# A four-layer attention and mixture-of-experts kernel: TensorE's start freed from the tokens, and the tokens' transfer in two pieces

## What was changed

TensorE no longer waits for the tokens ahead of its first instruction. ScalarE issues two transfers instead of one: first the tokens of tile A (columns 0 to 127 of `small`, 64 KB), then the tokens of tile B with the identity (128 KB), each with its own semaphore. VectorE's first statistics wait for the piece of their own tile, and TensorE waits for the second piece ahead of the first transposes, which read the identity.

```diff
--- before.py
+++ after.py
@@ -196,9 +196,9 @@
         def keys(buf, t, rows_=P):
             return buf[0:rows_, t * KC:(t + 1) * KC]
 
-        (in_x, in_first, in_second, in_rest, in_rows, in_mask0, in_mask3, in_f0, in_l1k, in_l1q,
+        (in_x, in_x2, in_first, in_second, in_rest, in_rows, in_mask0, in_mask3, in_f0, in_l1k, in_l1q,
          in_l1v, in_l1o, in_l3) = sems(*["in_" + n for n in (
-             "x", "first", "second", "rest", "rows", "mask0", "mask3", "f0", "l1k", "l1q",
+             "x", "x2", "first", "second", "rest", "rows", "mask0", "mask3", "f0", "l1k", "l1q",
              "l1v", "l1o", "l3")])
         PARTS = 2
         in_f1 = [sem(f"in_f1_{i}") for i in range(PARTS)]
@@ -261,6 +261,8 @@
 
         def norm_pe(pe, n, t):
             pe.wait_ge(xn_ready[t], n + 1)
+            if n == 0:
+                pe.wait_ge(in_x2, 16)
             if n == 2:
                 pe.wait_ge(consts_ready, 5)
             pe.transpose(side[t][3][:, 0:P], norm_dst(n, t), ident).then_inc(xnT_psum[t], 1)
@@ -355,7 +357,7 @@
             def dve(s, dve, ch):
                 t, k = s.t, s.k
                 if k == 0:
-                    dve.wait_ge(in_x, 16)
+                    dve.wait_ge((in_x, in_x2)[t], 16)
                     norm_stats_dve(dve, ch, 0, t)
                     ch.after()
                     dve.tensor_scalar(tok(xn, t), tok(x_res, t), mv[:, t, 0:1], None, ALU.subtract).then_inc(xn_ready[t], 1)
@@ -1747,7 +1749,8 @@
 
         @block.scalar
         def _(act):
-            act.dma_start(small[:, 0:N_X], small_d[:, 0:N_X]).then_inc(in_x, 16)
+            act.dma_start(small[:, 0:P], small_d[:, 0:P]).then_inc(in_x, 16)
+            act.dma_start(small[:, P:N_X], small_d[:, P:N_X]).then_inc(in_x2, 16)
 
             def all_act(name):
                 for stage in streams[name]:
@@ -1757,8 +1760,6 @@
 
         @block.tensor
         def _(pe):
-            pe.wait_ge(in_x, 16)
-
             def all_pe(name):
                 for stage in streams[name]:
                     yield from stage.pe(pe)
```

## The computation

```python
x = x + L0_xattn(layernorm(x), ctx, mask0)      # one head, keys are the context times W
x = x + L0_ffn(layernorm(x))                    # 8 experts, top 1, GELU, 128 hidden
x = x + L1_xattn(layernorm(x), ctx, ctx)        # 16 heads of 64, keys and values from ctx
x = x + L1_ffn(layernorm(x))                    # 8 experts, top 2, GELU, 512 hidden, then a layer norm
x = x + L2_xattn(layernorm(x), ctx, ctx)        # one head
x = x + L2_ffn(layernorm(x))                    # low rank, tanh GELU
x = x + L3_xattn(ctx, layernorm(x), mask3)      # 8 heads over context and latents
x = x + L3_ffn(layernorm(x))                    # self-attention, then 8 experts, top 1, ReLU, 512 hidden
```

## The kernel as it stood

| What | Value |
|---|---|
| time, median of 3 runs | 185.01 us (184.77 to 185.41) |
| profiled execution, its own time | 185.11 us |
| span of the slowest core in the profile | 183.2 us |
| span and mean granted TensorE clock, core 3 | 183.2 us, 0.980 |
| core 6 | 183.2 us, 0.981 |
| core 1 | 182.6 us, 0.981 |
| core 7 | 182.6 us, 0.991 |
| core 4 | 181.9 us, 0.991 |
| core 0 | 181.3 us, 1.000 |
| cores 5 and 2 | 180.5 and 180.3 us, 1.000 |
| TensorE products busy, core 3 | 162.0 us (88% of the span) |
| ScalarE, VectorE busy, core 3 | 107.4 us, 105.5 us |
| the tokens' transfer (192 KB), issue to landing | 3.9 us |
| the four layer-1 blocks (512 KB each), issue to landing, median | 13.9 us |

### Profiler output for the unedited kernel

One profiled execution on the slowest core, in us unless ns is written; L12 is line 12 of the kernel. 1 busy time (PEld: TensorE's weight loads), 2 busy tenths in 40 slices (PEclk: granted clock), 3 DMA queues, 4 the chain that ended last, 5 costly groups with the idle time before them and its releaser, 6 DMA issues.

```text
span 183.2 us, 3785 instructions; the slowest of 8 cores (180.3 to 183.2 us)
## 1 busy us (share of the span) xinstructions
PE 162.0 (88%) x1380; PEld 143.4 (78%) x1380; DVE 105.5 (58%) x345; ACT 107.4 (59%) x333; POOL 29.2 (16%) x72
## 2 busy tenths in 40 slices
PE   0998897899889999999788799999779699999994
PEld 0977775678669999999675689788464579999994
DVE  0557498598798456122778745566798864221222
ACT  3065336686698636757645537683286956767570
POOL 1601003012335031000223110013211122000000
PEclk9999999999999999999999999999975999999999
DMA  5999999979920000000000000000000000000000
GB/s 144 256 235 253 285 342 345 353 268 330 390 100 4 0 2 4 0 0 4 0 0 5 0 0 0 5 0 2 4 0 0 0 4 0 4 2 0 0 4 29
DMA packets 2754, 15.44 MB, mean 84 GB/s; under 512 B 432, under 2 KB 1200, under 8 KB 1840
## 3 DMA queue, kind: packets, MB, share of 16 engines
q1 hardware_dynamic: 2592, 15.01, 25.6%
q10 hardware_dynamic: 144, 0.20, 0.3%
HBM read 15.07 MB, written 0.13 MB: 83 GB/s over the span
## 4 chain that ended last, share of the span: by engine, by line
PE 72%; DVE 10%; DMA 8%; ACT 4%; issue 2%; SPq 1%; POOL 1%; DVEq 0%
PE psum L496 17%; PE psum L482 16%; DMA l_w<-in_l 8%; PE psum L901 3%; PE psum L1188 3%; PE psum L1394 2%; PE psum L1210 2%; PE psum L1237 2%; PE psum L733 2%; PE psum L889 2%; PE psum L723 2%; PE psum L1403 1%; PE psum L895 1%; DVE small L568 1%; PE psum L266 1%
## 5 line engine op out<-in xcount | busy, mean ns | idle before, releaser
L555 ACT ACTIVATE ebuf<-psum,small 128x128 f32<-128x128 f32 x144 | 40.4, 380 | 15.8 <-PE psum L482 15.8
L496 PE MATMUL psum<-f_w,ebuf 128*128 128x128 f32 x288 | 37.9, 276 | 0.9 <-ACT cwT L541 0.9
L482 PE MATMUL psum<-xnT,f_w 128*128 128x128 f32 x288 | 37.4, 277 | 0.0
L496 PEld LDWEIGHTS psum<-f_w,ebuf 128*128 128x128 f32 x288 | 34.8, 192 | 1.5 <-issue 1.5
L482 PEld LDWEIGHTS psum<-xnT,f_w 128*128 128x128 f32 x288 | 34.6, 192 | 0.3 <-issue 0.2
L568 DVE SCALAR_TENSOR_TENSOR small<-psum,cw,small 128x128 f32<-128x128 f32 x32 | 11.0, 350 | 14.7 <-PE psum L496 14.0
L252 POOL TENSOR_TENSOR rstd<-ve,mhalf 128x1 f32<-128x1 f32 x18 | 9.9, 549 | 59.8 <-DVE ve L238 48.5
L568 DVE SCALAR_TENSOR_TENSOR moe<-psum,cw,moe 128x128 f32<-128x128 f32 x16 | 5.4, 350 | 9.7 <-PE psum L496 9.5
L396 PE MATMUL psum<-once 128*128 128x128 f32 x34 | 6.3, 341 | 4.7 <-DMA small<-in_small 4.7
L396 PEld LDWEIGHTS psum<-once 128*128 128x128 f32 x34 | 5.6, 249 | 4.7 <-DMA small<-in_small 4.7
L266 PE MATMUL psum<-small,xn 128*128 128x128 f32 x14 | 4.0, 295 | 5.6 <-DVE xn L247 5.6
(11 more groups left out here) (232 smaller groups left out, 325.3 us busy)
## 6 DMA issues: line engine op xcount, KB each, us to landing
f_w<-in_f SPq DMA_DIRECT2D x4, 2048.0 KB, 35.4
l_w<-in_l SPq DMA_DIRECT2D x4, 512.0 KB, 13.9
small<-in_small SPq DMA_DIRECT2D x1, 1458.5 KB, 19.9
f_w<-in_f SPq DMA_DIRECT2D x1, 1024.0 KB, 10.1
l_w<-in_l SPq DMA_DIRECT2D x1, 1024.0 KB, 22.7
rows<-in_rows SPq DMA_DIRECT2D x1, 320.0 KB, 15.6
small<-in_small SPq DMA_DIRECT2D x1, 216.0 KB, 4.7
small<-in_small ACTq DMA_DIRECT2D x1, 192.0 KB, 3.9
```

The lines of the kernel that those rows point to most:

```text
L482: ins = pe.matmul(s.hidden(k), s.w1(k // M.fc, k % M.fc), tok(xnT, s.t), start=True, stop=True)
L496: ins = pe.matmul(s.y_at(e), s.h_at(e, c), s.w2(e, c), start=(c == 0), stop=(c == M.fc - 1))
L555: act.activation(s.h_at(k // M.fc, k % M.fc), s.hidden(k), M.func, bias=W(M.b1)[:, k:k + 1]).then_inc(hT_ready[t], 1)
```

## Measured

Slower: a run takes 0.83% more time than it did.

| | Before | After |
|---|---|---|
| time, median of 6 runs | 185.03 us (184.77 to 185.41) | 186.62 us (185.56 to 188.98) |
| ratio to before, 95% interval | | 1.0083 (1.0048 to 1.0119) |
| profiled execution, its own time | 185.11 us | 186.08 us |
| spans of the eight cores, their mean and longest | 181.95 and 183.2 us | 182.64 and 184.3 us |

A forecast was written before the change was run, and what follows sets the result against it. The slowest core sets the time, held by the wait for the third layer-1 weight block: -1.3 us on core 6, 0 on core 3, so about 183.2 us stays. Taking 0.2 us off the 185.0 us median gave 184.8 us, between 184.0 and 186.0.

The forecast's parts named there:

- the first products would start near 1.1 us: TensorE's fourteen warm-up instructions, freed from the tokens' wait on core 3, start near 1.1 us instead of 4.69 us.
- the head start: Everything behind TensorE's warm-up comes up to 3.5 us earlier, but this does not survive the third layer-1 weight block's wait.
- at most 1.3 us: Gain on core 6 at the value rows, reached at 17.94 us, with their weight block landed at 16.6 us.
- the time from the value rows to the output rows: Taken as 9.22 us on core 3 and 9.11 us on core 6, so what follows moves with the value rows.
- a change of 0: Core 3, already idle 0.98 us for the third layer-1 weight block at 18.64 us, gains nothing.
- The sum: -1.3 us on core 6 and 0 on core 3, both spanning 183.2 us; the slowest core keeps about 183.2 us.
- The 0.2 us taken off the median: Taken off the median of 185.0 us because which core is last varies with the transfers.
- The falling clock: TensorE, idling some 3 us more ahead of 18.64 us, drops its clock: about 186.2 us; chance of slower 0.25.

## Looking back

### Why the prediction was wrong

The prediction said 184.8 us, between 184.0 and 186.0 us, with no change beyond 0.3% as the likeliest outcome. Measured were 186.62 us and a ratio of 1.0083 (1.0048 to 1.0119). In what follows the value block is the third block of the layer-1 weights, the value rows are the first products that need it (line 714 before, 716 after), and the output rows are the first products of line 733 (735 after).

**The main cause.** TensorE, which now starts 3.1 us earlier, idles for longer ahead of the value rows, and its clock falls. In the profile after, four of eight cores wait 3.09 to 4.14 us there, then run at a granted clock of 0.50 (1.2 GHz) for about 3.4 us, and take 10.6 us instead of 9.2 us from the value rows to the output rows. These are 1.4 us in which the later work is held up, and three of the four cores are the three that end last (184.0 to 184.3 us). On core 0 another 1.5 us of its 2.9 us come from a value block that landed later than before. With the lifted wait alone the kernel took 186.20 us (ratio 1.0052, 1.0004 to 1.0100); with the whole change, but 21 instead of 7 warm-up products to fill the time, it took 185.02 us (1.0007, 0.9971 to 1.0042) and in its profile no core lost its clock there. In the kernel before, with idle time put in ahead of the value rows and nothing else changed, the four cores that idled 3.20 to 4.09 us lost the clock and took 10.6 to 11.7 us to the output rows, and the four that idled up to 2.79 us took 9.2 us.

**What was right.** That the first products would start near 1.1 us (1.08 us), that the head start would run into the wait for the value block, and that nothing in the change moves this block: issued at 3.5 us, it took 13.7 us to land on average, before and after. Also that an early-landing block lets a core gain: core 6 reached the value rows at 16.09 us instead of 17.94 us, and its span went from 183.2 to 181.4 us. That is 1.8 us and not at most 1.3 us, because the block took 12.5 us to land there instead of 13.1 us.

**The step that failed.** The prediction took the time from the value rows to the output rows as fixed at 9.1 to 9.2 us, because two cores agreed on it (all eight do), and so gave the cores that already waited a change of 0. In that reading idle time ahead of a wait is free. But of the two cores one had waited 0.98 us there and the other not at all, and the change put 3.09 to 4.14 us in its place on five cores, of which four then took 10.6 us instead of 9.2 us. The constant held only for the idle times that the trace of before contained. The sum also went by cores 3 and 6 as the ones that end last. After the change these were cores 0, 1 and 5, with 181.3, 182.6 and 180.5 us before. The 0.2 us taken off the median rested on no row; the median went up by 1.6 us.

**The outcome that had been named and given too little weight.** The falling clock was told as the strongest way to the other side, with 186.2 us and a chance of 0.25 for slower. Its mechanism is the one measured. It named products of doubled length for some 1 to 3 us; measured were about 3.4 us at 0.50, which cost 1.4 us. What spoke for more weight could be read beforehand: the prediction itself has the first products, behind an idle start, at 3.36 us for fourteen, 240 ns each, and in the trace of before the same instructions later take 0.89 us for eight on core 6 (12.88 us in its chain of waits), 111 ns each. So an idle TensorE had been seen to start at about half its later speed, and 3 us more of idle time were forecast. The Trainium skill, "TensorE: Matmul & The Clock Gate", section "HAM oscillation — how this bites in real kernels", describes a kernel whose TensorE drops to the lower clock behind each wait for a transfer. The trace agrees on core 1, with a wait of 3.09 us and 0.50 behind it, and not on core 2, where 3.45 us were followed by 1.00.

**Why the slowest core pays, and not only the average.** In the profiled executions the average core lost 0.7 us, but the time is that of the slowest. The kernel before already loses clock late, between 132 and 150 us: cores with two separate low stretches there take 156.0 to 156.1 us from the output rows to the end, cores with none 154.5 us. With the change, cores 1 and 5 have the early stretch and both late ones, 1.4 and some 1.5 us on the same core. Over the executions that the comparisons rest on, a mean granted clock of 0.973 or less, which goes with three or more low stretches (a double one counted as two), is seen on 3 of 224 cores with the kernel before, on 7 of 40 with the change, on 4 of 72 with the lifted wait alone, on none of 80 with the transfer split alone, and on 2 of 72 with the change and 21 warm-up products. The early loss does not bring more loss late: over the seven profiles of before, after and the experiments, the stretch from the output rows to the end took 155.0 us on average on the 18 cores whose clock had fallen early, and 155.0 us on the 38 others. By the start of TensorE it was 155.1 us on the 32 cores that start early and 154.9 us on the 24 others, with single cores between 154.4 and 156.1 us. Whether the early start costs some 0.2 us there is open; the run with 21 warm-up products, which starts as early, shows no such loss in its time.

**How idle time and clock go together.** All eight cores of the seven profiles, by the wait ahead of the value rows:

| Wait | Cores | Of these, clock lowered in the wait or behind it |
|---|---|---|
| up to 1.63 us | 36 | 0 |
| 1.94 to 2.79 us | 5 | 3 |
| 3.09 to 4.14 us | 15 | 14 |

Without the profile of the lifted wait alone the last row reads 8 of 9. Ahead of the earlier key rows, a wait of 1.60 us was followed by a low stretch on one core of the kernel with the change and eight more products, and a wait of 1.76 us on core 3 of the changed kernel was not. The same wait does not always end the same way: 3.45 us kept the clock on one core, 2.58 us lost it on another. What decides in between is open; it was not tried. The Trainium skill, "TensorE: Matmul & The Clock Gate", section "Part 1: The HAM clock gate", says that the moment of the change depends on a period that runs freely and not from the kernel's start, so that it varies from run to run. That would give such a middle group, but no run here tests it. The traces show that the fall can come inside the wait, up to 1.9 us ahead of the first product, or up to 1.4 us behind it.

**What the other half does.** The tokens in two pieces measured 1.0014 (0.9979 to 1.0048) alone; there TensorE started 0.5 us later than before (4.7 us instead of 4.2 us), as the second piece landed later than the one transfer had. In the changed kernel tile A's statistics start 0.6 us earlier on average (3.6 us instead of 4.2 us), but with the wait lifted TensorE is busy with its warm-up until 4.4 us anyway. Whether it adds to the loss of the whole change (1.0083) over that of the lifted wait alone (1.0052) can't be told: the intervals overlap.

### What to carry to other kernels

When a change makes an engine ready earlier than a transfer that it needs, nothing is gained behind that transfer, and for TensorE something can be lost: here waits of 3 us and more were followed by the lower clock on 14 of 15 cores, at 1.4 to 1.7 us each, and at 2.1 to 2.6 us on the four where the low stretch was double. Before lifting an early wait, find the next one that ends last, work out how long it becomes, and compare that with the idle times that the trace contains; a stretch timed behind 1 us of idle time says nothing on the same stretch behind 4 us. If no work can be moved into the gap, filler products can cover it: 14 more warm-up products, some 4 us of work, brought the time back (1.0007), and 8 products ahead of the wait, 1.95 us, did not (1.0129). Nothing in between was tried.

### What the runs showed of the hardware that was not expected

The clock often falls when work is already back. On core 0 after the change the granted clock was 1.00 through a wait of 4.14 us and 0.97 in the microsecond from 19 to 20 us, the first with work again, and 0.50 from 20 to 23 us, with TensorE busy for most of that. Of the 17 cores on which it fell near the value rows, 13 lost it 0.05 to 1.4 us behind their first product. The other four lost it inside the wait, 0.9 to 1.9 us ahead of that product, and these are the four with a double low stretch. One of them is core 0 with the lifted wait alone, whose first product came at 18.79 us:

```profile
core 0: us, PE busy (x) PEld busy (x) DVE busy (x) ACT busy (x) POOL busy (x), PEclk, DMA share, GB/s
17.00:18.00 1.00, 0.00 (x0) 0.00 (x0) 0.27 (x1) 0.00 (x0) 0.00 (x0) 0.95 0.83 212
18.00:19.00 1.00, 0.21 (x1) 0.21 (x2) 0.00 (x0) 0.00 (x0) 0.00 (x0) 0.50 1.00 278
```

The low stretches that end inside the span last about 3.4 us or 6.8 us in every profile, early and late in the kernel. And the granted clock doesn't show the slow start: it reads 1.00 from 1.1 to 4.5 us, while the products there take 240 ns each, more than twice the 111 ns of the same instructions later; there the instructions' durations have to be read.
